# A two-layer graph kernel: row scatters issued ahead of the first gather group, and table pieces spread over more substeps

## What was changed

Two parts. The scatter of tile k-3 moves from behind group 1 to a place between the own-row gather and group 0. The pieces of the table stage get other offsets: statistics 2..6 become 5, 6, 7, 9, 10, the root 4 becomes 8, the rows 7 become 11, the store 8 becomes 13; the load stays at 0. So a piece's store (substep 13) is now issued behind the next piece's load (substep 8), not ahead of it.

```diff
-                        c = table_piece(j, s, 8)
+                        c = table_piece(j, s, 13)
                         if c is not None:
                             store_table(c)
                         c = table_piece(j, s, 0)
...
                     gather_own(k)
+                    if k >= 3:
+                        scatter_row(k - 3)
                     for g in range(NR):
                         gather_group(k, g)
-                        if g == 1 and k >= 3:
-                            scatter_row(k - 3)
...
-                        for piece in range(5):
-                            c = table_piece(j, s, 2 + piece)
+                        for piece, offset in enumerate((5, 6, 7, 9, 10)):
+                            c = table_piece(j, s, offset)
                             if c is not None:
                                 norm_quarter(c, piece)
...
-                        for offset, piece in ((4, table_root), (7, table_rows)):
+                        for offset, piece in ((8, table_root), (11, table_rows)):
```

## What the kernel has to compute

```python
# layer 0
h = jnp.maximum(_layernorm(x, axis=-1), 0.0)
...
vals, idx = jax.lax.top_k(scores, S)                 # S = 25 lowest-numbered neighbours
feats = jax.vmap(lambda x, i: x[i])(X, idx)          # gather
agg = feats.max(axis=2)
h = jnp.concatenate([X, agg], axis=-1)
out = jax.nn.relu(jnp.einsum('bnf,fo->bno', h, W) + b)
x = x + out
# layer 1, on h = relu(layernorm(x))
h = jnp.einsum('bnd,hde->bhne', nodes_embed, W)
weight = e_src + e_dst where adj is 1, leaky_relu, softmax over the neighbours
out = relu(attention @ h + bias) + h, layer norm per head, x = x + out
```

## The kernel as it stood

| what | value |
|---|---|
| median of 3 executions | 4562.43 us (4562.18 to 4563.98) |
| the profiled execution, its time and span | 4556.2 us, 4554.6 us |
| busy over the span: VectorE, TensorE, ScalarE, GpSimd | 3749.7 us (82%), 3223.6 us (71%), 2929.1 us (64%), 2580.5 us (57%) |
| DVE idle ahead of L720, statistics of a table piece, waiting for the load | 175.7 us |
| table<-outq store (L487), issue to landing | 3.3 us, x64 |
| DMA share, 200 to 300 us | 0.56, at 189 GB/s |
| first gather groups on GpSimd | from about 380 us |

### Its profile

The page is one execution under the profiler, slowest core; times in us unless marked ns, Lnnn a source line. Parts: engine busy times, 40 slices in busy tenths (PEclk is TensorE's granted clock), DMA queues, the critical chain, the costliest instruction groups (busy, mean ns, idle before and its releaser), DMA issues. The chain is left out here.

```text
span 4554.6 us, 139632 instructions
## 1 busy us (share of the span) xinstructions
PE 3223.6 (71%) x55988; PEld 2949.1 (65%) x55988; DVE 3749.7 (82%) x10303; ACT 2929.1 (64%) x6970; POOL 2580.5 (57%) x2564
## 2 busy tenths in 40 slices
PE   1111443278866987598868887698759875999797
PEld 1111222178866887488757877688758865988797
DVE  5666786699979998899888998899889968776666
ACT  4443332267766877677766776687767756677675
POOL 0013777657774777567755777477756776774000
PEclk9999555589987999799988998799979997999899
DMA  5556775556565666566655656566646544553221
GB/s 186 181 189 207 239 218 164 181 162 212 189 200 163 207 197 200 151 196 201 195 163 164 215 181 202 159 213 196 200 148 196 163 143 131 153 167 115 65 79 31
DMA packets 365761, 788.21 MB, mean 173 GB/s; under 512 B 95137, under 2 KB 180786, under 8 KB 365106
## 3 DMA queue, kind: packets, MB, share of 16 engines
q1 hardware_dynamic: 236082, 424.25, 29.2%
q0 software_dynamic: 129024, 354.98, 25.7%
HBM read 625.22 MB, written 153.76 MB: 171 GB/s over the span
## 5 line engine op out<-in xcount | busy, mean ns | idle before, releaser
L567 POOL DMA_INDIRECT gath<-table,sidx x2176 | 2186.7, 1005 | 1104.8 <-issue 622.2
L1227 ACT ACTIVATE rb<-srcb,kd 128x512 bf16<-128x512 f32 x2048 | 1424.7, 718 | 713.9 <-DVE gt L801 643.9
L1071 PE MATMUL acc<-val,gt 128*128 128x130 bf16 x24576 | 1673.7, 226 | 76.8 <-DVE gt L801 61.1
L1071 PEld LDWEIGHTS acc<-val,gt 128*128 128x128 bf16 x24576 | 1531.1, 100 | 150.4 <-DVE gt L801 78.1
L679 DVE TENSOR_REDUCE part<-gath 128x128 f32<-128x768 f32 (+6 forms) x768 | 1074.2, 1401 | 87.9 <-DMA gath<-table,sidx 87.9
L801 DVE TENSOR_TENSOR gt<-rb,maskq 128x512 bf16<-128x512 bf16 x2048 | 839.8, 418 | 230.3 <-PE acc L1071 161.6
L1087 PE MATMUL macc<-val,maskq 128*128 128x65 bf16 x24576 | 855.2, 195 | 67.6 <-issue 51.1
L1087 PEld LDWEIGHTS macc<-val,maskq 128*128 128x128 bf16 x24576 | 819.1, 99 | 74.2 <-issue 71.5
L980 PE MATMUL tps<-identb,mask_h 128*128 128x128 bf16 x2048 | 197.2, 253 | 468.7 <-ACT mask_h L1143 468.6
L980 PEld LDWEIGHTS tps<-identb,mask_h 128*128 128x128 bf16 x2048 | 149.7, 114 | 503.2 <-ACT mask_h L1143 485.5
L546 POOL DMA_INDIRECT idxs_d<-stage,ranku x128 | 130.4, 1019 | 352.9 <-DVE ranku L662 314.2
(11 more groups left out here) (157 smaller groups left out, 4025.4 us busy)
## 6 DMA issues: line engine op xcount, KB each, us to landing
adj_h<-adj SPq DMA_DIRECT2D x256, 512.0 KB
maskT_d<-mT SPq DMA_DIRECT2D x128, 512.0 KB
maskq<-maskT_d SPq DMA_DIRECT2D x128, 512.0 KB
gath<-table,sidx POOLq DMA_INDIRECT x2176
table<-outq SPq DMA_DIRECT2D x64, 512.0 KB, 3.3
srcb<-src_d SPq DMA_DIRECT2D x128, 256.0 KB
hpl<-rows_d SPq DMA_DIRECT2D x128, 130.0 KB, 2.3
hq<-rows_d SPq DMA_DIRECT2D x32, 520.0 KB
```

The costliest lines, as they stand in the source:

```text
L567: pool.indirect_dma_start(out=gath[g][:, i, :], out_offset=None, in_=table_h[0:2 * (k // NT + 1) * ROWS], in_offset=at(sidx[k % 6][:, firs ...
L1071: ins = mm(o, gt[n % D][:, t * P:(t + 1) * P], val[:, jt * H + h, part, :], start=(jt == 0 and part == 0 and t % 2 == 0), stop=(jt == NT - ...
L1227: a.activation(rb[n % DR][:], srcb[h % 2][:], ACT.Relu, bias=kd[b % 2][:, jt, h:h + 1], scale=BIG).then_inc(relu_ok, 1)
```

## Forecast, written ahead of the run

Bounds: a load-to-store loop in the first stage, then GpSimd's issues to about 900 us, then VectorE's waits for scatters. 4562 - 80 - 70 = 4412 us, with 8 us allowed for slower transfers 4420, range 4360 to 4490.

## On the chip

Run time went down by 3.8%.

| | before | after |
|---|---|---|
| median | 4562.31 us (4 runs, 4555.47 to 4563.98) | 4385.69 us (4 runs, 4383.47 to 4390.65) |
| ratio, 95% interval | | 0.9617 (0.96 to 0.9634) |
| span of the profiled execution | 4554.6 us | 4384.3 us |
| DVE busy | 3749.7 us (82%) | 3751.6 us (86%) |
| POOL busy | 2580.5 us (57%) | 2579.2 us (59%) |

What follows compares the result with a forecast made beforehand.

Steps and rivals of the forecast that it cites:

- The wait for the scores: At six graph boundaries VectorE stands 76.8 us until a graph's last scatter is done; the earlier scatter was to save 50 us.
- landing and reload: At the graph boundaries, the part of VectorE's 76.8 us of standing that was to remain after the earlier scatter; no separate size.
- An issue 15 us earlier: In GpSimd's list the scatter moves ahead of two groups, some 12 issues of 1.25 us, so it leaves 15 us earlier.
- The wait for a row buffer: VectorE stands 27.2 us ahead of reusing a row buffer; the earlier scatter was to save 20 us.
- The table stage: First stage, until the gathers begin: some 43 pieces at 1.9 us less each, about 80 us saved.
- slower transfers: Allowance of 8 us added to the forecast time, as the DMA share rises to about 0.7.
- Its sum of 13.9 us for two pieces: Table loop over two buffers with the new offsets, from load through rows to store landing: 13.9 us, 7.0 us a piece.
- the further pieces give nothing: From the first gathers to about 900 us GpSimd sets the pace, 80 issues in 100 us; later table pieces gain nothing.
- the load no longer follows the store: In the table loop, new offsets free the next piece's load from the store: 7.0 us a piece instead of about 8.9.
- The way to the other side: Scatter waits for its row's projection, delaying first groups 2 us in 128 tiles; table gain lost: about 4640 us; slower 0.04.

## Afterwards

### Why the prediction was right, and where its terms were off

The prediction added up two gains and placed both rightly: a shorter loop in the stage that builds the table, and scatters that no longer stand behind gathers in GpSimd's list. The measured 4385.7 us lies in its range of 4360 to 4490, 34 us under its 4420. The sizes were less good than the total suggests, as told below. The main cause of the measured outcome is two waits of VectorE taken away. One is its wait for a graph's scores, 96.2 us at seven boundaries before and 1.8 us after; with only the last scatter of each graph moved the kernel took 4459.3 us against 4554.6 us for the kernel before, measured beside it, 95 us less (with all 128 moved, 4450.6 us). The other is its wait for table loads, 175.7 us before and 91.5 us after, in a serial loop of load, rows and store; with the table offsets alone changed the kernel took 4480.8 us, 74 us less than the same 4554.6.

**The wait for the scores: forecast 50 us, measured 95 us. This is the mis-sized term that matters.** Two things failed in it. It counted the six boundaries after 1000 us alone (76.8 us) and put the first one at nothing without a reason; but there, too, VectorE stood 19.35 us for the scores, and with only the last scatters moved it reached that point 16.5 us earlier (866.5 against 883.0 us). And it took off landing and reload, as if they stayed as a rest. An issue 15 us earlier, which it assumed, already exceeds the mean wait of 12.8 us, so there is no such rest; and at a graph's last tile the scatter moved ahead of fifteen gathers and not twelve: at the second boundary it left 24.1 us behind the own-row gather before and 1.25 us behind it after. In the kernel after, at that same boundary, the scatter leaves at 1245.15, the scores' load at 1255.51 as SyncE comes to it, and VectorE has other work up to the point of use at 1262.06. Between the first and the last boundary 82.7 us were gained, against 76.8 us of waits.

**The wait for a row buffer: forecast 20 us, measured about 8 us.** With all scatters moved but the last of each graph the kernel took 4545.8 against 4554.1 us. The wait went from 48.0 us to nothing, and the wait for gathered rows rose by 33.6 us. Whether VectorE came too early for these rows or the rows too late behind the scatter is open.

**The table stage: forecast 80 us, less 8 us for slower transfers; measured 74 us with that part alone.** That these totals are so close is luck: the gain up to the first gathers was forecast too large, and a gain after them was left out. The prediction took 8.9 us a piece before, from the time since the start of the program, and 7.0 us after. From store to store of pieces 8 to 40 it was 8.6 and 7.4 us, and up to step 22, in which the first gathered rows are reduced, the gain was 54 us. Its sum of 13.9 us for two pieces had 3.9 us for the load's landing (measured 2.9), 6.0 us to the end of the rows (6.1 in the buffer without a gap) and 4.0 us for the store's issue and landing (5.0); these errors cancel, 14.1 us in all, and the mean over more pieces is longer. The statement that the further pieces give nothing, as GpSimd sets the pace from the first gathers on, was wrong: between steps 22 and 30 another 17 us were gained, while some 20 of the 64 pieces were still to come. GpSimd was not yet full there. Between 400 and 500 us it was busy 59.65 us with 63 instructions before and 75.72 us with 80 after, and 80 in 100 us is what it also does later, between 700 and 800 us. VectorE's waits for table loads between steps 22 and 30 went from 37.9 to 7.1 us at the same time.

**The cause of the table's gain was named half.** The prediction said that the load no longer follows the store. With that order alone changed (the store at substep 13, all else as before) the kernel took 4519.7 us, 35 us less: the store then leaves 3.6 to 3.9 us after its rows are ready, because SyncE waits ahead of it for ScalarE's masks (2.7 and 2.0 us) and for the landing that frees the next load's buffer. With VectorE's and ScalarE's offsets alone changed it took 4612.0 us, 57 us more. Only both together give 74 us: the rows come later, nearer to the time at which SyncE reaches their store (0.0 and 1.6 us in the kernel after). Which of the later offsets matters was not tested. The Trainium skill, page "DMA: Bandwidth & Descriptors", section "Anatomy of one DMA — SWDGE (gpsimd) path", says that a DMA's wait for a semaphore happens on the engine that issues it and that the DMA engines never wait; the traces agree for SyncE, where with the order alone changed a store whose rows end at 188.43 us leaves at 192.07, behind a load that waits for its buffer until 191.13.

**The way to the other side did not happen, and its sum was wrong.** The fear was that the scatter, ahead of all gathers, waits 2 us for its projection in 128 tiles, for a time of about 4640 us; 128 times 2 us on 4562 us would be 4818 us. It waited in 3 tiles, 28.4 us in all, against 5 and 29.3 us before.

### What to carry to other kernels

Waits that happen once in sixteen tiles can be worth more than those at many tiles: here eight reordered scatters of 128 gave 95 us. Ask which issue the rare consumer waits for, and put that one ahead of bulk issues that could wait. Where one engine issues both loads and stores in order, a store placed ahead of the next load makes two buffers work as one; moving it behind was here only half of the cure, as the producers had to be moved so that the store is ready when its place comes. And an idle time taken away is worth what the next wait does not take back (48 us of row-buffer waits gave 8).

### What the runs showed of the hardware

The landing of a table store, 512 KB, depended on what was issued just ahead of it more than on how busy the DMA was. In the kernels where the store comes first its median was 3.3 us (before, with the offsets alone, and with the scatter edits that keep the table as it was), and in those where it follows the next load, 5.3 to 5.6 us. The share of busy DMA doesn't explain it. Before, between 400 and 500 us, the share was 0.70 and the median landing 3.5 us; with only the order changed, between 200 and 300 us, the share was 0.58 and the median 5.0 us. Within that last kernel the stores differ too: the one at 187.04 us, 0.4 us behind a mask's store and 2.7 us behind an adjacency load, let the next load leave 4.1 us later, and the one at 192.07, 0.5 us behind an adjacency load of 512 KB, 5.5 us later. In return the load of the next piece, no longer behind a store, had a median landing of 2.9 us and not 3.8. That the earlier transfer's packets are served first is an inference from these numbers and was not tested by itself. The Trainium skill, page "DMA: Bandwidth & Descriptors", section "Queues, rings and completion order", says that on each DMA engine descriptors are consumed in ring order; the landings of 4.1 and 5.5 us agree with that, but don't prove it.
